# A mixture of experts computed by gathered tiles of 256 rows in place of every token through every expert

## What was changed

Tokens sorted by expert in DRAM.

The units form four groups of four. For each unit the router's choice is turned into a rank of every token within its expert (m_rank), and the normalized rows are scattered, each twice, into a DRAM buffer with one region per expert (m_scatter, 8 indirect DMAs from GpSimd). When a group is complete, m_totals computes how many tiles of 256 rows each expert needs; the program always runs 23 tiles for a group (16 full ones and up to 7 for part-filled ends). For every tile GpSimd gathers the rows (x_load) and the weights of its expert (w_load) by indirect DMA, and the tile is transposed, projected, gated, projected down and stored to DRAM. m_gather fetches both results of each token of a unit (8 indirect DMAs), m_combine weights and adds them. The split weights of the mixture move from SBUF to a DRAM table that is written at the start, and the scatter buffers are filled with zeros at the start.

The steps of a group are shared out over the next four passes, in 12 slots ("|") between the last attention steps of a pass; the last group's steps follow after everything else. The first mixture stays as it was.

```diff
-C_RSPLIT = C_L1 + E1 * 4 * D
-C_L2 = C_LWO + D
+GROUPS = (4, 4, 4, 4)
+SLOTS = 256
+HALVES = SLOTS // P
+TILES = [n * 2 * N // SLOTS + E1 - 1 for n in GROUPS]
 ...
-    a_scores:11 a_values:9 m_top_b:1 m_up:1,1 m_top_c:1 a_scores:12 m_up:1,2 a_values:10 a_scores:13
-    m_down:1,0 m_up:1,3 a_norm:0+ a_values:11 m_up:1,4 a_scores:14 m_up:1,5 m_down:1,1 m_up:1,6 a_values:12
-    m_up:1,7 a_scores:15 m_down:1,2 m_up:1,8 a_values:13 m_up:1,9 m_down:1,3 m_up:1,10 m_down:1,4 m_up:1,11
-    a_values:14 m_up:1,12 a_centre:0+ m_down:1,5 m_up:1,13 a_values:15 m_up:1,14 a_turn:0+ a_turn_out:2
-    m_down:1,6 m_up:1,15 a_turn_out:3 a_out:1 b_norm+ m_down:1,7
+    a_scores:8 a_scores:9 l_norm2 a_scores:10 m_turn_x:1 a_values:8 m_router:1 m_top_a:1 a_scores:11
+    m_top_b:1 a_values:9 m_rank m_top_c:1 a_scores:12 m_scatter
+REST = """
+    | a_values:10 | a_scores:13 | a_norm:0+ a_values:11 | a_scores:14 | a_values:12 | a_scores:15 | a_values:13 |
+    a_values:14 | a_centre:0+ | a_values:15 | a_turn:0+ a_turn_out:2 | a_turn_out:3 | a_out:1 b_norm+
+"""
 ...
+def group_steps(g):
+    n, first = TILES[g], FIRST_TILE[g]
+    out = [([("m_totals", (g,)), ("x_load", (first,)), ("w_load", (first,)), ("x_load", (first + 1,))], 1.0)]
+    for j in range(n + 1):
+        if j < n:
+            out.append(([("t_turn", (first + j,))], 0.6))
+        if j + 2 < n:
+            out.append(([("x_load", (first + j + 2,))], 0.1))
+        if j:
+            out.append(([("t_down", (first + j - 1,))], 1.0))
+        if j + 1 < n:
+            out.append(([("w_load", (first + j + 1,))], 0.1))
+        if j < n:
+            out.append(([("t_up", (first + j,))], 1.5))
+    units = range(FIRST_UNIT[g], FIRST_UNIT[g] + GROUPS[g])
+    for i in units:
+        if i > units[0]:
+            out.append(([("m_combine", (i - 1,))], 1.0))
+        out.append(([("m_gather", (i,))], 1.0))
+    out.append(([("m_combine", (units[-1],))], 1.0))
+    return out
 ...
+    for g in range(len(GROUPS) - 1):
+        for n, part in enumerate(shares(group_steps(g), GROUPS[g + 1])):
+            beside[FIRST_UNIT[g + 1] + n] = part
+    for n in range(units):
+        order += one_pass(n, units, beside[n])
+    order += [step_of(text, units - 1) for text in FRONT.split() if not text.startswith("a_")]
+    for steps, _ in group_steps(len(GROUPS) - 1):
+        order += steps
 ...
+        XROWS = E1 * PER_EXPERT + MOST_TILES * SLOTS
+        table = nc.dram_tensor("expert_table", [E1 * P, 10 * D], F32, kind="Internal").ap()
+        WT = sb("WT", [P, 2, 10 * D])
+        xs_in = sb("xs_in", [P, 3, HALVES * D])
+        y_in = sb("y_in", [P, 2, T, D])
 ...
         def _(sp):
+            sp.dma_start(WF[:, :], wf).then_inc(setup_dma[-2], 16)
+            sp.dma_start(table[:, 8 * D:10 * D], w2).then_inc(table_ready, 16)
+            sp.wait_ge(zeros_ready, 1)
+            for p in range(2):
+                for r in range(0, XROWS, 16 * P):
+                    rows = min(16 * P, XROWS - r)
+                    sp.dma_start(xs_rows[p][r:r + rows, :].rearrange("(p r) d -> p (r d)", p=P),
+                                 zeros[:, 0:rows]).then_inc(rows_zero, 16)
+            def weights(k):
+                e = k - len(PIECES)
+                if e < -1:
+                    return
+                sp.wait_ge(weights_ready, k + 1)
+                if e >= 0:
+                    for part, c0 in ((part_hi, 0), (part_lo, 4 * D)):
+                        sp.dma_start(table[rows, c0:c0 + 4 * D]..., part...).then_inc(table_ready, 16)
+                if e + 2 < len(EXPERTS):
+                    sp.dma_start(stage[k + 2], wr[:, a:b]).then_inc(setup_dma[k + 2], 16)
 ...
+            def m_scatter(i):
+                pool.wait_ge(m1.placed.sem, m1.placed.at(i, 1))
+                for n in range(2):
+                    for t in range(T):
+                        pool.indirect_dma_start(out=xs_rows[GROUP_OF[i] % 2], out_offset=..., in_=xm[:, t, :], ...)
+            def w_load(q):
+                if q >= 2:
+                    pool.wait_ge(t_y.sem, t_y.at(q - 2, 1))
+                pool.indirect_dma_start(out=WT[:, q % 2, :], in_=table, in_offset=...)
+            def x_load(q):
+                if j == 0:
+                    pool.wait_ge(m1.indexed.sem, m1.indexed.at(g, 1))
+                    pool.wait_ge(m1.scattered.sem, m1.scattered.at(FIRST_UNIT[g] + GROUPS[g], 0))
+                if q >= 3:
+                    pool.wait_ge(t_turned.sem, t_turned.at(q - 3, 1))
+                pool.indirect_dma_start(out=xs_in[:, q % 3, :], in_=xs_rows[g % 2]..., in_offset=...)
+            def m_gather(i):
+                pool.wait_ge(m1.fetch_placed.sem, m1.fetch_placed.at(i, 1))
+                if i:
+                    pool.wait_ge(m1.combined.sem, m1.combined.at(i, 0))
+                for n in range(2):
+                    for t in range(T):
+                        pool.indirect_dma_start(out=y_in[:, n, t, :], in_=y_rows[g % 2], in_offset=...)
 ...
+            def t_up(q):                                   # TensorE
+                pe.wait_ge(t_w[q % 2], 16 * (q // 2 + 1))
+                pe.wait_ge(t_xl.sem, t_xl.at(q, 1))
+                for j in range(J1):
+                    last = t_part(q, bank(B_TWO)[:, j * SLOTS:(j + 1) * SLOTS], j * D)
+                for j in range(J1):
+                    last = t_part(q, bank(B_TWO + 1)[:, j * SLOTS:(j + 1) * SLOTS], (J1 + j) * D)
+            def t_down(q):                                 # TensorE
+                pe.wait_ge(t_hid.sem, t_hid.at(q, 1))
+                for c in range(HALVES):
+                    for j in range(J1):
+                        last = pe.matmul(bank(B_ONE)[:, c * P:c * P + P], t_hid_buf[:, q % 2, h0:h0 + P],
+                                         WT[:, q % 2, w0:w0 + D], start=(j == 0), stop=(j == J1 - 1))
 ...
             def f_project(i):                              # ScalarE and VectorE
+                if i == 0:
+                    dve.wait_ge(table_ready, 16 * (1 + 2 * len(EXPERTS)))
 ...
+            def m_combine(i):                              # VectorE
+                dve.wait_ge(m1.gathered.sem, m1.gathered.at(i + 1, 0))
+                dve.wait_ge(x_again.sem, x_again.at(i + 1, 0))
+                for n in range(2):
+                    for t in range(T):
+                        last = dve.scalar_tensor_tensor(row, y_in[:, n, t, :], share[:, i % LIVE, n, t:t + 1], row, ...)
+            def t_up(q):                                   # VectorE
+                dve.wait_ge(t_th.sem, t_th.at(q, 1))
+                dve.scalar_tensor_tensor(h, h, 1.0, bank(B_TWO), ALU.add, ALU.mult).then_inc(t_gated.sem, 1)
+                dve.wait_ge(t_gated.sem, t_gated.at(q, 1))
+                dve.wait_ge(t_value.sem, t_value.at(q, 1))
+                dve.tensor_tensor(h, h, bank(B_TWO + 1), ALU.mult).then_inc(t_hid.sem, 1)
```

More of the change, by code:

```diff
@@ L79 @@
 PIECES = (pieces(C_QK, C_FQ, V_NW, 3) + pieces(C_FQ, C_F1, V_G1, 1) + pieces(C_F1, C_LQ, V_G2, 2)
-          + pieces(C_LQ, C_L1, None, 1) + pieces(C_L1, C_RSPLIT, None, 4))
+          + pieces(C_LQ, C_SPLIT, None, 1))
+EXPERTS = pieces(C_E1, C_INPUT, None, 4)
 A_PIECES = 3
-ORDER = """
+GROUPS = (4, 4, 4, 4)
+FIRST_UNIT = [sum(GROUPS[:g]) for g in range(len(GROUPS))]
+GROUP_OF = [g for g, n in enumerate(GROUPS) for _ in range(n)]
+SLOTS = 256
+HALVES = SLOTS // P
+TILES = [n * 2 * N // SLOTS + E1 - 1 for n in GROUPS]
+FIRST_TILE = [sum(TILES[:g]) for g in range(len(GROUPS))]
+TILE = [(g, j) for g, n in enumerate(TILES) for j in range(n)]
+MOST_TILES = max(TILES)
+PER_EXPERT = max(GROUPS) * N
+LIVE = max(a + b for a, b in zip(GROUPS, GROUPS[1:]))
+FRONT = """
     a_qk:0,0,0 a_qk:0,0,1 f_turn_x a_qk:0,1,0 f_project f_scores:0 f_scores:1 a_scale:0,0,0 a_qk:0,1,1
@@ L124, in with_weights @@
[L124 to L133, removed]
-    return out
-FIRST = with_weights(ALONE)
-LAST_BUT_ONE = [step for step in PASS if step[0] < 2]
@@ new lines, with step_of @@
+"""
+NORM_STEPS = ("b_norm", "f_norm", "l_norm", "l_norm2")
+def step_of(text, unit):
+    name, _, args = text.rstrip("+").partition(":")
+    return name, (unit, *(int(a) for a in args.split(",") if a))
+def group_steps(g):
[18 more added lines that the diff above has]
+    out.append(([("m_combine", (units[-1],))], 1.0))
+    return out
@@ new lines, in shares, with one_pass @@
+def shares(parts, count):
+    total, out, done = sum(cost for _, cost in parts), [[] for _ in range(count)], 0.0
+    for part in parts:
+        out[min(count - 1, int((done + part[1] / 2) / total * count))].append(part)
+        done += part[1]
+    return out
+def one_pass(n, units, beside):
+    order, total = [], sum(cost for _, cost in beside)
+    texts = FRONT.split() + REST.split()
+    slots, seen, done, at = texts.count("|"), 0, 0.0, 0
+    for text in texts:
+        if text == "|":
+            seen += 1
+            while at < len(beside) and (done + beside[at][1] / 2) * slots <= total * seen:
```

(217 more changed lines are left out.)

395 lines of the change are left out of this document (271 added, 124 removed).

## What the kernel has to compute

```python
logits = flat @ Wr.T                                   # 8 experts
weights, ids = jax.lax.top_k(logits, 2)                # two experts per token
weights = jax.nn.softmax(weights, axis=-1)
router_weights = jnp.zeros((N, E)).at[rows, ids].add(weights)
h = jnp.einsum('nc,efc->nef', flat, W1)                # every expert: 128 -> 2 x 256
val, gate = (h[..., :F], h[..., F:])
act = val * jax.nn.silu(gate)
expert_outputs = jnp.einsum('nef,ecf->nec', act, W2)   # 256 -> 128
out = jnp.einsum('nec,ne->nc', expert_outputs, router_weights)
```

## Baseline

| | |
|---|---|
| median time | 3298.8 us |
| the profiled execution's own time | 3298.42 us |
| its span | 3296.6 us |
| busy: TensorE | 2966.7 us, 90% of the span |
| VectorE | 2169.4 us, 66% |
| ScalarE | 1461.4 us, 44% |
| GpSimd | 489.2 us, 15% |
| mean granted TensorE clock | 0.948 |
| moved by DMA | 19.22 MB |

### Its profile

One profiled execution on the slowest core, in us unless ns is written; L12 is line 12 of the kernel. 1 busy time (PEld: TensorE's weight loads), 2 busy tenths in 40 slices (PEclk: granted clock), 3 DMA queues, 4 the chain that ended last, 5 costly groups with the idle time before them and its releaser, 6 DMA issues.

```text
span 3296.6 us, 49966 instructions
## 1 busy us (share of the span) xinstructions
PE 2966.7 (90%) x19680; PEld 2514.3 (76%) x19680; DVE 2169.4 (66%) x5623; ACT 1461.4 (44%) x2305; POOL 489.2 (15%) x246
## 2 busy tenths in 40 slices
PE   5899999999999999999998999989899998999977
PEld 4677777877777877777877778877777877777765
DVE  4467676676767667676676766667676676767655
ACT  3445454444544344354444544355454354445322
POOL 1211111011111011111011111011111011111000
PEclk8899899898999999899999999999999899999968
DMA  2000000000000000000000000000000000000000
GB/s 96 4 1 2 6 3 6 2 1 6 3 6 3 3 4 2 6 3 6 2 2 6 2 6 3 2 4 3 6 3 6 1 3 6 3 6 1 2 3 4
DMA packets 19400, 19.22 MB, mean 6 GB/s; under 512 B 1120, under 2 KB 17888, under 8 KB 19040
## 3 DMA queue, kind: packets, MB, share of 16 engines
q1 hardware_dynamic: 19168, 16.03, 1.5%
HBM read 11.84 MB, written 4.19 MB: 5 GB/s over the span
## 4 chain that ended last, share of the span: by engine, by line
PE 77%; DVE 10%; ACT 8%; issue 2%; POOL 2%; DMA 0%; SPq 0%; POOLq 0%; DVEq 0%; ACTq 0%
PE PS L480 26%; PE PS L560 14%; PE PS L738 11%; PE PS L546 5%; PE PS L532 5%; PE PS L645 4%; PE PS L580 4%; POOL prs L457 2%; PE PS L570 2%; PE PS L622 2%; PE PS L631 2%; DVE ss L944 1%; ACT arena L821 1%; ACT pT L772 1%; ACT arena L768 1%
## 5 line engine op out<-in xcount | busy, mean ns | idle before, releaser
L891 ACT ACTIVATE arena<-PS 128x512 f32<-128x512 f32 x400 | 238.5, 596 | 662.6 <-PE PS L480 662.2
L560 PEld LDWEIGHTS PS<-vx,pT 128*128 128x128 f32 x4096 | 493.2, 193 | 40.0 <-issue 20.5
L560 PE MATMUL PS<-vx,pT 128*128 128x65 f32 x4096 | 497.6, 275 | 4.8 <-DVE arena L966 3.3
L738 PE MATMUL PS<-WF,arena 128*128 128x128 f32 x3200 | 414.4, 279 | 3.3 <-DVE xr L1180 1.7
L452 POOL TENSOR_TENSOR rn<-ss,half_neg 128x16 f32<-128x16 f32 x128 | 375.3, 2950 | 277.3 <-DVE ss L945 277.3
L738 PEld LDWEIGHTS PS<-WF,arena 128*128 128x128 f32 x3200 | 384.3, 192 | 41.8 <-issue 29.2
L480 PE MATMUL PS<-xTh,WH 128*128 128x512 f32 x864 | 384.7, 445 | 26.1 <-DVE xTh L990 19.9
L1159 DVE SCALAR_TENSOR_TENSOR arena<-arena,PS 128x512 f32<-128x512 f32 x400 | 275.1, 688 | 200.7 <-ACT arena L891 197.5
L457 POOL TENSOR_TENSOR prs<-parg,half_neg 128x8 f32<-128x8 f32 (+1 forms) x64 | 74.6, 1166 | 2090.2 <-DVE parg L1047 969.8
L798 ACT ACTIVATE pT<-PS 128x1024 f32<-128x1024 f32 x256 | 258.4, 1021 | 278.0 <-PE PS L546 276.8
L1180 DVE SCALAR_TENSOR_TENSOR xr<-PS,comb,xr 128x128 f32<-128x128 f32 x1024 | 287.6, 343 | 109.3 <-PE PS L738 108.6
(11 more groups left out here) (150 smaller groups left out, 4595.4 us busy)
## 6 DMA issues: line engine op xcount, KB each, us to landing
xin<-in_x SPq DMA_DIRECT2D x32, 128.0 KB, 2.1
out_x<-xr SPq DMA_DIRECT2D x16, 256.0 KB, 2.3
arena<-in_wr SPq DMA_DIRECT2D x7, 512.0 KB, 6.3
WF<-in_wf SPq DMA_DIRECT2D x1, 2240.0 KB, 14.5
arena<-in_wr SPq DMA_DIRECT2D x2, 578.0 KB, 7.3
arena<-in_wr SPq DMA_DIRECT2D x1, 196.0 KB, 7.7
arena<-in_wr SPq DMA_DIRECT2D x1, 144.0 KB, 6.2
VEC<-in_vec SPq DMA_DIRECT2D x1, 128.0 KB, 3.3
```

Source lines behind the costliest of these rows:

```text
L560: last = pe.matmul(bank(A_OUT)[:, c0:c0 + DH + 1], pT[:, g % 3, e, kc, qc * P:qc * P + P], vx[:, kc, 2 * j + e, :], start=(kc == 0), stop= ...
L738: last = pe.matmul(bank(B_ONE)[:, t * P:t * P + P], hid[:, s % 4, t * P:t * P + P], WF[:, m.down_col(s):m.down_col(s) + D], start=(j == 0) ...
L891: act.activation(th[:, s % 2, :], bank(B_TWO), ACT.Tanh, scale=0.5).then_inc(m.th_ready.sem, 1)
```

## A guess before measuring

TensorE was taken to bound the kernel, busy 65.46 of 67 us in a middle-pass stretch. The sum 3298.8 - 100 - 40 + 156 + 35 gave 3350 us, 8 in 10 between 3180 and 3520.

## Timing with the edit

New time over old: 1.084, so slower.

The changed kernel takes 3580.8 us (median of 4 runs, 3575.4 to 3586.9) against 3301.7 us for the kernel before in the same series: 1.084 times as long, with a 95% interval from 1.079 to 1.089. The forecast was 3350 us, with a range from 3180 to 3520.

A forecast was written before the change was run, and what follows sets the result against it.

The forecast's parts named there:

- 16 us of products by the forecast's count: Tile products in a pass with tiles: 5.75 tiles a unit at about 2.8 us each, so 16 us a unit.
- what a pass gets back: Middle passes: of 42 us dense products, passes 1 to 3 save 33 us each, twelve passes with tiles 25 us each.
- The waits: Twelve passes with tiles: in-order queue waits from gathers (8 us a unit), scatters and group starts, about 260 us, leaving -40.
- The ends: Last group without attention beside it: 23 tiles at some 6 us, plus 75 for start and gathers: +156 us.
- Zeroing and the table: Zeroing 22.8 MB in DRAM takes 148 us ahead of later loads on the same queue, partly hidden: +35 us.
- Passes 1 to 3: These passes hold no tiles and were to save 33 us each: -100 us.
- The other side: Gathers and weights arrive unseen behind attention, twelve passes keep 240 of 300 us: 3150 us; chance of faster 0.33.

## Review

### Why the prediction was wrong

**The main cause.** The tiles save nothing: they cost 408 to 439 us where the dense mixture that they replace cost 409, so the sorting (125 us) and the gathers of the results (134 us) come on top unpaid. Parts were taken out one after the other (spans of the profiled executions, us; the second and third kernel were executed once, and executions of the kernel before range from 3286 to 3320, so steps some 30 us apart are hardly different):

| kernel | span | step |
|---|---|---|
| before | 3296.6 | |
| before without the second mixture's products | 2887.7 | dense products -409 |
| changed, without tiles and without the gathers of their results | 3012.5 | ranks, scatters, totals, combines, table and zeros +125 |
| changed, without those gathers | 3451.6 | tiles +439 |
| changed | 3585.2 | gathers +134 |

The dense mixture takes 16 x 4096 rows through an expert for 409 us, 6.2 ns a row. The tiles take 92 x 256 rows, 2.8 times fewer, for 439 us, 18.6 ns a row; taken out while the gathers stay, they are worth 408 us. The order of a tile's steps could not have turned the outcome: with each tile's transpose put one tile ahead the kernel took 3527.7 us, 42 to 53 us less, and was still 7% slower than before. In each of passes 4 to 15 leaving out the tiles saved 24.3 us, for 16 us of products by the forecast's count, where leaving out the dense mixture saved 22.5, for 42.3 us of products; behind the last pass, where no attention stands beside them, the last group's tiles cost 146 us, where the dense mixture cost 48.

**The step that failed: what a pass gets back.** The forecast read 42.3 us of dense products from a stretch in which TensorE was busy 65.46 of 67 us and took that as what a pass gets back: 33 us in each of passes 1 to 3, which have no tiles, and in the twelve others 25 us free after 16 us of tile products, 492 us for the twelve with those products. Measured over passes 4 to 15, the kernel before without the dense mixture's products is shorter by (2372.0 - 2102.1) / 12 = 22.5 us a pass, 270 us in all. The missing 222 us are nearly the whole miss of 231; the errors of the other terms cancel to within some 15 us. The windows over passes 4 to 15, first of the kernel before, then without the dense products (columns: length, busy TensorE, weight loads, VectorE, ScalarE, GpSimd, granted clock, DMA share, GB/s), show where it went:

```profile
753.56:3125.57 2372.01, 2181.96 (x14757) 1853.61 (x14755) 1608.16 (x4178) 1093.75 (x1728) 365.09 (x179) 0.97 0.01 4
```

```profile
662.82:2764.89 2102.07, 1879.70 (x12062) 1602.85 (x12061) 1248.41 (x3422) 978.04 (x1534) 365.03 (x180) 0.89 0.01 4
```

Idle time grew by only 2.7 us a pass. TensorE's busy time fell by 25.2 us instead of 42.3, and the granted clock from 0.97 to 0.89. Length times clock, an estimate from these two rows, is 2301 and 1871 us, a difference of 35.8 us a pass. By this estimate 13 of the missing 20 us are the lower clock of the products that stay, and some 6 are busy time that had been counted twice: in the stretch that the forecast read (1480 to 1547 us) the busy times of TensorE's lines, each by itself, sum to 71.7 us where the engine was busy for 65.46. That the clock costs time shows in the kernel before alone: two passes next to each other, with the same 1232 matmuls, differ by 6.5 us, one at 0.94 and one at 0.99. At that rate a clock lower by 0.08 would cost some 10 us, so 10 to 13 us a pass is the estimate.

```profile
1347.50:1548.70 201.20, 186.95 (x1232) 159.23 (x1231) 134.23 (x349) 91.33 (x144) 30.48 (x15) 0.94 0.01 4
1548.70:1743.39 194.69, 177.66 (x1232) 151.02 (x1231) 134.09 (x349) 90.90 (x144) 30.48 (x16) 0.99 0.01 4
```

At the end of a pass without the dense products the clock is 0.55 for 10.7 us; about the same place in the kernel before shows 1.00:

```profile
1351.00:1361.70 10.70, 9.87 (x51) 9.71 (x52) 3.06 (x7) 1.20 (x2) 0.00 (x0) 0.55 0.01 2
```

```profile
1537.00:1547.00 10.00, 10.00 (x82) 9.50 (x81) 6.27 (x15) 2.39 (x4) 0.00 (x0) 1.00 0.01 2
```

Ahead of it, from 1341 to 1351 us, TensorE had been busy 8.35 of 10 us; in the kernel before, from 1527 to 1537 us, it was busy throughout. What the lower level does is seen on one line of the changed kernel: 32 instructions of the attention's output product take as long at a clock of 1.00 as 16 do at 0.51.

```profile
1512.55 3.75 PE L823 MATMUL PS<-WF,arena 128*128 128x128 f32 x16 [11.31 <-DVE arena L1297]
...
1747.16 3.74 PE L823 MATMUL PS<-WF,arena 128*128 128x128 f32 x32
```

The two levels are 1.2 and 2.4 GHz. The Trainium skill, "TensorE: Matmul & The Clock Gate", Part 1, says that activity releases the throttle and that the half-rate level is the default; the rows here agree: the 16 instructions at 0.51 follow 11.31 us without work, and passes 1 to 15 have a clock of 0.94 to 0.99 with the dense products and of 0.84 to 0.94 without. No run held the clock up by itself, so its share is read from the rows and not separately tested.

**The waits, right in sum and by luck.** 260 us had been set against the twelve passes, about 96 for the gathers and the rest for the sorting and the start of each group. Measured there: sorting and its start 71 us, the gathers 88, the tiles 292, which is 100 above the 192 forecast for their products: 259 us. The gathers, put at 8 us a unit with no row to price them, were nearly right, and the trace shows them as forecast, a wait of an engine that executes its steps in order. But sorting and starts were put at more than twice their cost, and the 100 us inside the tiles had not been named at all for these passes; TensorE was busy with the tiles' transposes and products for 20.9 us a pass and not 16, at clocks of 0.81 to 0.91, and the rest was not taken apart. Part of it is the wait for VectorE's split inside each tile, 116.8 us in the whole run, of which 42 to 53 came back when the transpose was put one tile ahead.

**The ends.** The last group was forecast at +156 us (6 us a tile, 75 for start and gathers) and the end measured +162: a tile took 5.5 us, the gathers 62. Its tiles run at the pace of their own chain: with the weights gathered only twice a tile still took 5.5 us, with the transposes one tile ahead 5.2. Zeroing and the table were put at 35 us, and the first pass became 11 us longer. Passes 1 to 3 gave 66 us instead of 100: leaving out the dense products gives 89 there, and the rest is lost to ranks and scatters and to the clock, which is 0.83 in pass 3. Two sums of the forecast are slightly off and change nothing: 140 + 75 - 60 is 155 and not 156, and 22.8 MB at the rate of 2240 KB in 14.5 us take 144 us and not 148.

**The other side.** The way to a faster kernel was that the twelve passes keep 240 of their 300 us because gathers and weights arrive unseen. Even without any tiles and gathers passes 4 to 15 together are only 199 us shorter than before, so no hiding of loads could have kept 240.

### What to carry to other kernels

Price what a change removes by what the stretch does without it, not by the busy time of its lines: the dense products here gave back 22.5 of 42.3 us a pass, and the clock of the matmuls that stayed fell with them from 0.97 to 0.89. Fewer rows is a gain only if the cost per row holds: 2.8 times fewer rows at three times the price each gained nothing before any gather was paid. What went into that price was shown for the order of a tile's steps (42 to 53 us) and for the weight gathers (24 to 40 us); the rest was not taken apart. Where results come back by indirect DMA, do not bunch them ahead of a combine on an engine that also serves the critical chain: four in a row held TensorE to 18 busy us of 62.

### What the runs showed of the hardware

An indirect DMA takes GpSimd 0.95 to 0.96 us in the median, and the next can start about 1.26 us after it, whether 64 KB are gathered, 64 KB scattered or 640 KB of weights gathered. The Trainium skill, "DMA: Bandwidth & Descriptors", SWDGE vs HWDGE vs iDMA, says that GpSimd itself computes the descriptors of such a DMA; the 916 us of GpSimd, from 489, agree: 440 indirect DMAs of 0.96 us are 422 of the 427 us more. A gather of 640 KB landed 4.8 us after its issue, one of 64 KB after 2.5: ten times the bytes for twice the time. The clock takes, by the estimate above, half or more of what the dense products did not give back: its mean over passes 4 to 15 fell from 0.97 to 0.89, while TensorE was still busy 89% of those passes, against 92% before.
